# Attention on one core: score blocks in three banks of 512 queries, maximum tiles of 1024 keys in two pairs of banks

## What was changed

- Scores go into three banks of 512 queries, where they went into two pairs of banks of 1024. The exponential is issued once for each 512.
- A maximum tile has 1024 keys, where it had 512: two matmuls into a pair of banks and one reduction of 1024. There are two such pairs, where there were three single banks. A head has 32 tiles, where it had 64.
- A phase issues half blocks with maximum tiles between them: one half, then tile, half, half, tile, half, and so on.
- Basis and output steps that used these banks use parts of the new ones.

```diff
-MAXW = 512
+MAXW = 1024
 NMAX = KT * (T // MAXW)
-SHARED = 3
+SHARED = 2
+SCORES = 3
 STACKS = 3
 RING = 7
 GROUPS = (3, 3, 3, 3, 4) * NQB
-MAX_IN = (7, 6, 7, 5, 8, 7, 6, 5, 5, 8)
+MAX_IN = (4, 3, 3, 3, 4, 3, 3, 2, 3, 4)
 LU_AT = {3: 0, 7: 1}
 OUT_AT = {1: 1, 6: 0}
+HALVES = 2 * SLOTS
+HALVES_OF_BLOCK = 2 * KT
+BETWEEN = (0, 1, 0, 1, 0, 1, 0, 1)
...
-        sc = [psum(f"scoresT{i}", [P, QB]) for i in range(2)]
-        shared = [psum(f"shared{i}", [P, 512]) for i in range(SHARED)]
+        sc = [psum(f"scoresT{i}", [P, 512]) for i in range(SCORES)]
+        shared = [psum(f"shared{i}", [P, MAXW]) for i in range(SHARED)]
...
             def exps(n, p):
                 for i in range(n * SLOTS + STARTS[p], n * SLOTS + STARTS[p] + GROUPS[p]):
-                    act.wait_ge(sc_done, i + 1)
-                    if i >= RING:
-                        act.wait_ge(av_done, i - RING + 1)
-                    act.activation(pr[i % RING][:, :], sc[i % 2][:, :], ACT.Exp, scale=SCALE).then_inc(exp_done, 1)
+                    for x in range(2):
+                        act.wait_ge(sc_done, 2 * i + x + 1)
+                        if x == 0 and i >= RING:
+                            act.wait_ge(av_done, i - RING + 1)
+                        act.activation(pr[i % RING][:, x * 512:(x + 1) * 512], sc[(2 * i + x) % SCORES][:, :], ACT.Exp,
+                                       scale=SCALE).then_inc(exp_done, 1)
...
-            def scores(n, s):
-                i, u = n * SLOTS + s, n % STACKS
-                if s == 0:
+            def half_scores(n, y):
+                i, u = n * HALVES + y, n % STACKS
+                if y == 0:
                     pe.wait_ge(row_in[u], 32 * (n // STACKS + 1))
-                if i >= 2:
-                    pe.wait_ge(exp_done, i - 1)
-                qb, m = s // KT, s % KT
-                for x in range(2):
-                    last = pe.matmul(sc[i % 2][:, x * 512:(x + 1) * 512], k[u][0:STK + 2, m * P:(m + 1) * P],
-                                     q[u][0:STK + 2, qb * QB + x * 512:qb * QB + (x + 1) * 512], start=True, stop=True)
-                last.then_inc(sc_done, 1)
+                if i >= SCORES:
+                    pe.wait_ge(exp_done, i - SCORES + 1)
+                m, x = y // 2 % KT, y // HALVES_OF_BLOCK * 2 + y % 2
+                pe.matmul(sc[i % SCORES][:, :], k[u][0:STK + 2, m * P:(m + 1) * P],
+                          q[u][0:STK + 2, x * 512:(x + 1) * 512], start=True, stop=True).then_inc(sc_done, 1)
...
-                pe.matmul(bk[:, :], q[u][0:STK, qt * P:(qt + 1) * P],
-                          k[u][0:STK, kc * MAXW:(kc + 1) * MAXW], start=True, stop=True).then_inc(use_done, 1)
+                for y in range(2):
+                    last = pe.matmul(bk[:, y * 512:(y + 1) * 512], q[u][0:STK, qt * P:(qt + 1) * P],
+                                     k[u][0:STK, kc * MAXW + y * 512:kc * MAXW + (y + 1) * 512], start=True, stop=True)
+                last.then_inc(use_done, 1)
...
             def group_scores(n, p):
                 items = agenda(n, p)
-                for x in range(GROUPS[p]):
-                    for _ in range(1 + (x > 1)):
+                for x in range(2 * GROUPS[p]):
+                    for _ in range(BETWEEN[x]):
                         if items:
                             through_bank(*items.pop(0))
-                    scores(n, STARTS[p] + x)
+                    half_scores(n, 2 * STARTS[p] + x)
                 for item in items:
                     through_bank(*item)
```

More of the change, by code:

```diff
@@ L783, in attention @@
         pivot = sb("lu_pivot", [1, 3])
-        pA, pB, pC = sc[0], av, shared[SHARED - 1]
+        pA, pB, pC = (shared[0][:, 0:512], shared[0][:, 512:MAXW]), av, shared[1][:, 0:512]
         basis_mm, basis_ready, basis_chain, d_ready, sqrt_ready, lrow_ready, lu_chain = (
@@ L794, in load_stacks @@
                 if n >= STACKS:
-                    sp.wait_ge(sc_done, (n - STACKS + 1) * SLOTS)
+                    sp.wait_ge(sc_done, (n - STACKS + 1) * HALVES)
                 for dst, parts in ((q[u], ("q_hi", "q_hi", "q_lo")), (k[u], ("k_hi", "k_lo", "k_hi"))):
@@ L910, in _ @@
             for h in range(2):
-                last = pe.matmul(pA[0:RD, h * 512:h * 512 + HALF], ST[:, :], UT[:, h * HALF:(h + 1) * HALF], start=True, stop=True)
+                last = pe.matmul(pA[h][0:RD, 0:HALF], ST[:, :], UT[:, h * HALF:(h + 1) * HALF], start=True, stop=True)
             last.then_inc(basis_mm, 1)
@@ L922, in _ @@
             for h in range(2):
-                last = pe.matmul(pA[0:RD, h * 512:h * 512 + HALF], KTm[:, :], U1T[:, h * HALF:(h + 1) * HALF], start=True, stop=True)
+                last = pe.matmul(pA[h][0:RD, 0:HALF], KTm[:, :], U1T[:, h * HALF:(h + 1) * HALF], start=True, stop=True)
             last.then_inc(basis_mm, 1)
@@ L946, in weighted @@
                         pe.wait_ge(oT_ready, n * NQB + qb)
-                    pe.wait_ge(exp_done, i + 1)
+                    pe.wait_ge(exp_done, 2 * i + 2)
                     for x in range(2):
@@ L1018, in _ @@
                 for c in range(KC):
-                    last = pe.matmul(sc[1][0:rows(c), b * 512 + c * RD:b * 512 + (c + 1) * RD], UT[:, c * P:c * P + rows(c)],
+                    last = pe.matmul(sc[1 + b][0:rows(c), c * RD:(c + 1) * RD], UT[:, c * P:c * P + rows(c)],
                                      E[:, 0, b, :], start=True, stop=True)
@@ L1040, in _ @@
             dve.tensor_copy(ST[:, :], pC[0:RD, 0:RD]).then_inc(basis_ready, 1)
-            halves = pA[0:RD, :].rearrange("p (a b) -> p a b", a=2)[:, :, 0:HALF]
             dve.wait_ge(basis_mm, 4)
-            dve.tensor_copy(U1T[:, :].rearrange("p (a b) -> p a b", a=2), halves).then_inc(basis_ready, 1)
+            for h in range(2):
+                last = dve.tensor_copy(U1T[:, h * HALF:(h + 1) * HALF], pA[h][0:RD, 0:HALF])
+            last.then_inc(basis_ready, 1)
             dve.wait_ge(basis_mm, 5)
@@ L1052, in _ @@
             dve.wait_ge(basis_mm, 7)
-            dve.tensor_copy(UT[:, 0:D].rearrange("p (a b) -> p a b", a=2), halves).then_inc(basis_ready, 1)
+            for h in range(2):
+                last = dve.tensor_copy(UT[:, h * HALF:(h + 1) * HALF], pA[h][0:RD, 0:HALF])
+            last.then_inc(basis_ready, 1)
             dve.wait_ge(basis_mm, 8)
@@ L1074, in lu_step @@
             def lu_step(i, bk):
-                dve.tensor_copy(X2[0:RD, :, 0:RD], bk[0:RD, :].rearrange("p (a b) -> p a b", a=2)[:, :, 1:ML]).then_inc(lu_copied, 1)
+                dve.tensor_copy(X2[0:RD, :, 0:RD], bk[0:RD, 0:512].rearrange("p (a b) -> p a b", a=2)[:, :, 1:ML]).then_inc(lu_copied, 1)
                 dve.wait_ge(lu_copied, i + 1)
@@ L1101, in normalise @@
             def normalise(n, qb, bk):
-                ps = bk[:, :].rearrange("p (t x c) -> p x t c", x=2, c=VW)
+                ps = bk[:, 0:512].rearrange("p (t x c) -> p x t c", x=2, c=VW)
                 dve.reciprocal(rc[:, :, :], ps[:, :, :, HD]).then_inc(rc_done, 1)
@@ L1150, in _ @@
                 dve.memset(URI[r:P, b, KC - 1, :], 0.0)
-                dve.tensor_copy(URI[:, b, 0:KC - 1, :].rearrange("p a b -> p (a b)"), sc[1][:, b * 512:b * 512 + full])
-                dve.tensor_copy(URI[0:r, b, KC - 1, :], sc[1][0:r, b * 512 + full:b * 512 + full + RD])
+                dve.tensor_copy(URI[:, b, 0:KC - 1, :].rearrange("p a b -> p (a b)"), sc[1 + b][:, 0:full])
+                dve.tensor_copy(URI[0:r, b, KC - 1, :], sc[1 + b][0:r, full:full + RD])
 def load_parts(eng, dst_hi, dst_lo, hi, lo, sem):
```

## What the kernel has to compute

```python
qkv = (x @ w_qkv + b_qkv).reshape(b, n, 3, H, HD)            # H = 16, HD = 36
scores = jnp.einsum('bhnd,bhmd->bhnm', q, k) * HD ** (-0.5)  # 2048 x 2048, 2 x 16 times
attn = jax.nn.softmax(scores, axis=-1)
out = jnp.einsum('bhnm,bhmd->bhnd', attn, v)
...
x = x + gate_a[:, None, :] * (out @ w_proj + b_proj)
h = _modulate(_ln(x), shift_f, scale_f)
x = x + gate_f[:, None, :] * (jax.nn.gelu(h @ w_fc1 + b_fc1, approximate=True) @ w_fc2 + b_fc2)
...
U, _ = jnp.linalg.qr(P)                                      # 576 x 64
x_rot = x + jnp.einsum('btd,nd->btn', jnp.einsum('btd,bde->bte', z, R) - z, U)   # z = x U, R = expm(A(cond))
```

## Where the time went without the edit

| what | value |
| --- | --- |
| median time | 4208.93 us |
| the profiled execution's own time | 4211.17 us |
| its span | 4209.4 us |
| TensorE matmul busy | 4025.3 us (96%) |
| VectorE busy | 2086.9 us (50%) |
| ScalarE busy | 1345.9 us (32%) |
| in the stretch 1500 to 1600 us: TensorE, VectorE, ScalarE busy | 100.00, 70.10, 47.83 us |
| granted TensorE clock in that stretch | 1.00 |
| matmul records in that stretch | 415 |
| `av` matmul records from 1000 to 2600 us (128 a head) | 3094 |
| one exponential, 128 x 1024 (L890) | 1023 ns |

### Profiler output for the unedited kernel

The page is one execution under the profiler, slowest core; times in us unless marked ns, Lnnn a source line. Parts: engine busy times, 40 slices in busy tenths (PEclk is TensorE's granted clock), DMA queues, the critical chain, the costliest instruction groups (busy, mean ns, idle before and its releaser), DMA issues. The chain is left out here.

```text
span 4209.4 us, 45415 instructions
## 1 busy us (share of the span) xinstructions
PE 4025.3 (96%) x16606; PEld 2384.5 (57%) x16606; DVE 2086.9 (50%) x4269; ACT 1345.9 (32%) x1588; POOL 108.3 (3%) x113
## 2 busy tenths in 40 slices
PE   5899989999999999999999999979969999999998
PEld 2566654454444444444444444436757777777775
DVE  4444438666666666666666666615521122211221
ACT  0111112444444444444444444434410111111111
POOL 0000000000000000000000000000000000000000
PEclk8899997999999999999999999989989999999998
DMA  5232231212112121121212212035553343433332
GB/s 160 82 112 92 81 110 45 62 44 59 37 45 61 42 61 36 47 61 42 62 27 55 59 44 62 4 120 190 196 194 120 114 125 90 125 125 125 95 108 68
DMA packets 237229, 356.29 MB, mean 85 GB/s; under 512 B 117747, under 2 KB 127987, under 8 KB 223382
## 3 DMA queue, kind: packets, MB, share of 16 engines
q1 hardware_dynamic: 236814, 354.24, 28.4%
q10 hardware_dynamic: 264, 0.05, 0.0%
HBM read 243.50 MB, written 109.89 MB: 84 GB/s over the span
## 5 line engine op out<-in xcount | busy, mean ns | idle before, releaser
L1082 DVE TENSOR_REDUCE max_parts<-shared 128x1 f32<-128x512 f32 x2048 | 1311.1, 686 | 605.7 <-PE shared L957 600.6
L890 ACT ACTIVATE probs<-scoresT 128x1024 f32<-128x1024 f32 x1024 | 982.0, 1023 | 931.3 <-PE scoresT L936 931.3
L949 PE MATMUL av<-probs,v_stat 128*64 128x512 f32 x4096 | 949.3, 600 | 0.0
L957 PE MATMUL shared<-k_stack,q_stack 108*128 108x512 f32 x2048 | 783.5, 436 | 2.4 <-DVE basis_step L1070 1.9
L936 PE MATMUL scoresT<-q_stack,k_stack 110*128 110x512 f32 x2048 | 680.8, 414 | 8.3 <-ACT probs L890 8.3
L957 PEld LDWEIGHTS shared<-k_stack,q_stack 108*128 108x128 f32 x2048 | 392.7, 192 | 405.5 <-issue 248.3
L949 PEld LDWEIGHTS av<-probs,v_stat 128*64 128x64 f32 x4096 | 265.7, 136 | 468.5 <-issue 421.2
L1749 DVE CAST hid_hi<-hid 128x512 fp32r<-128x512 f32 x144 | 61.5, 427 | 844.4 <-ACT hid L1607 844.4
L936 PEld LDWEIGHTS scoresT<-q_stack,k_stack 110*128 110x128 f32 x2048 | 359.4, 190 | 189.3 <-ACT probs L890 132.4
L1722 PE MATMUL acc<-hid_hi,w_ring 128*128 128x512 f32 x1296 | 428.4, 402 | 1.3 <-DMA w_ring<-w_lo_scratch 1.2
L1607 ACT ACTIVATE hid<-hid_ps,b_fc 128x512 f32<-128x512 f32 x144 | 99.1, 688 | 906.7 <-PE hid_ps L1659 906.7
(11 more groups left out here) (240 smaller groups left out, 2725.8 us busy)
## 6 DMA issues: line engine op xcount, KB each, us to landing
w_ring<-w_hi_scratch SPq DMA_DIRECT2D x144, 288.0 KB, 2.6
w_ring<-w_lo_scratch SPq DMA_DIRECT2D x144, 256.0 KB, 3.3
q_stack<-q_hi_scratch SPq DMA_DIRECT2D x64, 288.0 KB
k_stack<-k_hi_scratch SPq DMA_DIRECT2D x64, 288.0 KB
x_blk<-in_x SPq DMA_DIRECT2D x9, 1152.0 KB, 6.7
w_part<-in_L_cond_w_fc SPq DMA_DIRECT2D x32, 324.0 KB, 4.4
w_hi_scratch<-w_part_hi SPq DMA_DIRECT2D x32, 324.0 KB, 5.2
w_lo_scratch<-w_part_lo SPq DMA_DIRECT2D x32, 324.0 KB, 5.1
```

Of the source, the lines that this page charges most:

```text
L890: act.activation(pr[i % RING][:, :], sc[i % 2][:, :], ACT.Exp, scale=SCALE).then_inc(exp_done, 1)
L949: last = pe.matmul(av[x * VW:(x + 1) * VW, :], vst[n % 2][:, m, :], pr[i % RING][:, x * 512:(x + 1) * 512], start=(m == 0), stop=(m == KT ...
L957: pe.matmul(bk[:, :], q[u][0:STK, qt * P:(qt + 1) * P], k[u][0:STK, kc * MAXW:(kc + 1) * MAXW], start=True, stop=True).then_inc(use_done, 1)
L1082: dve.tensor_reduce(mxp[:, qt, kc:kc + 1], bk[:, :], op=ALU.max, axis=AX.X).then_inc(use_free, 1)
```

## Expected

TensorE was taken to set the pace, its matmul count unchanged. Stalls of 5.0 us a head against 4.4 add some 16 us over 31 heads, opening and last head cancel: 4222 us predicted, range 4185 to 4256.

## On the chip

Change in run time: +0.48%.

The changed kernel takes 4229.45 us, the median of 5 runs between 4223.59 and 4233.73 us. Beside the kernel before, timed together with it (five runs in all, the median still 4208.93 us), the ratio is 1.0048, with a 95% interval from 1.0033 to 1.0063: slower by half a per cent, some 20 us.

A forecast was written before the change was run, and what follows sets the result against it.

The forecast's parts named there:

- The wait for the exponential goes: In each of a head's ten phases: with three banks, a 512-wide exponential is done by the time its bank is wanted.
- The guess of 0.60 us for an exponential of 512: ScalarE's exponential of a half block: about 0.60 us, taken from the 512-wide copy.
- A reduction of 1024 takes about 1.23 us: VectorE's reduction of a maximum tile: 1.07 ns an element from maximum and copy, so about 1.23 us for 1024.
- a phase with a fourth user: Five phases a head: the fourth user of the banks waits for the second reduction, near 3.4 us, losing 0.7 us.
- one with a third alone: Three phases a head: the third tile waits for the first reduction, ending about 2.2 us, and loses 0.2 us.
- one with a fourth behind four score blocks: Two phases a head: four score blocks stand between, so the fourth user's wait loses 0.45 us.
- Stalls of 5.0 us a head against 4.4 now: TensorE's stalls in a head: about 5.0 us after the change against 4.4 before, some 16 us more over 31 heads.
- The forecast's own rule: TensorE's stalls before the change: about half to two thirds of the waits for exponentials and maximum banks shows in TensorE.
- The opening, where TensorE computes only maximum tiles, gains 2 us: Opening of attention: fewer reductions make it 2 us shorter.
- The 2 us that the end without tiles was to lose: The last head: more exponentials lose as much as the opening gains, 2 us.
- A reduction shorter than linear would make it faster, 4165 us: Maximum tiles: reduction say 1.10 us, fourth users lose 0.45, stalls 3.0 us a head, about 4165 us; chance of faster 0.25.

## Afterwards

### Why the prediction was right

The prediction was that TensorE paces attention, that its matmuls stay the same, and that the change trades one stall for a slightly larger one: 4222 us, slower by 0.3%, within 4185 to 4256. Measured were 4229.45 us, slower by 0.48%. The mechanism was right; that the number came so close was luck in part, since errors of its terms cancel (the fourth point).

The main cause, shown: a maximum tile of 1024 keys keeps a pair of banks until a reduction of 1.22 us has ended (one of 512 took 0.69 us), and only two pairs are in flight, so TensorE waits for VectorE's release in every phase. With the same matmuls and the same pairs, but the reduction cut to half of each tile, the kernel took 4088 us. With the same order of matmuls and full maxima, but four single banks and reductions of 512, it took 4115 us, although VectorE then works a little longer on the same keys (3.68 us for six reductions of 512, 3.49 for three of 1024): what costs is how late a bank comes back. With half of each exponential left out instead it stayed at 4225 us, with 66.86 us a head against 66.89.

Point by point:

- *The wait for the exponential goes.* Half right. It still comes in every phase, 299 times where it was 301 between 700 and 2700 us, but its total fell from 115.7 to 57.5 us and its longest from 0.4 to 0.2 us. The guess of 0.60 us for an exponential of 512 was right (0.600). Almost nothing is lost by what is left: with the exponentials halved these waits were gone, and a head took 66.86 us against 66.89, since the tile behind them waits for its banks until the same time.
- *A reduction of 1024 takes about 1.23 us.* Right: 1.218. The line through a copy of 128 elements and a reduction of 512 held. The Trainium skill, "VectorE: DVE Perf Modes", in the section on the trn2 errata, gives 120 cycles plus one an element at 0.96 GHz from PSUM; an estimate from it is 0.658 us for 512 and 1.192 for 1024. The trace has 0.682 and 1.215 (medians), 23 ns more in both, and the same step of 533 ns.
- *In a phase, the third to take a pair of banks waits until the first reduction ends, the fourth (a tile, an output transpose, an LU step or the row of maxima) until the second ends near 3.4 us.* Right in kind and in time: an LU step as the fourth got its weights 3.42 us after the start of its phase. The sizes were too large. Taken as the difference to the kernel that reduces only half of each tile, a phase with a fourth user loses 0.51 to 0.62 us where 0.7 was forecast, one with a third alone 0.17 to 0.20 where 0.2 was, and one with a fourth behind four score blocks 0.30 to 0.32 where 0.45 was. Of the 0.60 us that the LU step's weights waited, 0.32 showed between the matmuls.
- *Stalls of 5.0 us a head against 4.4 now.* Both were about 0.9 too high, and the difference came out by luck. On the scale above the changed kernel loses 4.0 us a head (66.89 less 62.88), and the kernel before 3.5 (66.36 less 62.88), if its other order of matmuls costs nothing by itself, which no run shows. The forecast's own rule would have given less than 4.4: the waits that it read come to 5.7 us a head, and half to two thirds of that is 2.9 to 3.8. How the 3.5 divide into waits for exponentials and for banks is not shown. There is a slip in the sum, too: 0.6 us over 31 heads is 18.6, not 16, and the total of 4222 is 13 above the kernel before. Measured were 0.53 us a head.
- *The opening, where TensorE computes only maximum tiles, gains 2 us.* Wrong in sign: it took 3.3 us longer. It has 39 long reductions instead of 77 short ones. With three single banks VectorE reduced without a pause, a tile of 512 each 0.60 us, 46.2 us for 77. With two pairs it stands still 0.18 us before every second reduction, a tile of 1024 takes 1.27 us, and 39 take 49.5. The 2 us that the end without tiles was to lose came to 0.5.
- *A reduction shorter than linear would make it faster, 4165 us.* It was not shorter. But the lever was the right one: with half of each tile reduced, 0.53 us less a reduction were worth 141 us.

What the prediction did not see is how much the freed bank is worth. The three score banks free one bank, and as a fourth single maximum bank it brings far more than what the pairs save in reductions: four single banks took 4115 us, three of them 4244 us, in the same order of matmuls. The change spent that bank on wider tiles, and got fewer reductions, on an engine that was not the bottleneck, and a longer hold, on the path that was.

Not tried is the maximum part of the change beside the old score blocks. It needs four banks for scores, four for maxima and one for `av`, and the Trainium skill, "PSUM — Partial Sum Buffer", section "Specifications (TRN2)", gives eight banks of 512 float32 values. No run here shows a ninth; the kernels here use eight, and seven with three single banks. So the gain of the score part is known only beside single banks.

### What to carry to other kernels

Where a bank is handed back by another engine, count what is in flight and for how long: the reader's time for one tile, plus what lies between its end and the next matmul, against the matmuls that stand between a tile and the next user of its bank. Merging two tiles halves the reader's instructions but makes the first half wait for the second, and if the reader is not the bottleneck only that loss shows. When some change frees a bank, try it first as one more buffer of the old size.

### What was not expected of the hardware

- The reduction scales to two banks as it does in one: 682 ns for 512 elements, 1215 for 1024 across a pair (medians), so the fixed part is saved only once in two, some 150 ns of 1364.
- The distance from a release to the next matmul was steady in the places looked at. In the changed kernel the weight load started 0.04 to 0.07 us after the end of the reduction (a start plus 1.215 us), and the two matmuls behind it took 0.58 us (1510.21 to 1510.79) where two in a row take 0.46. With half of each exponential left out, the third tile's weights came 2.29 us after the start of the phase, and 2.28 with full ones.
